# Cross-attention on one core: softmax sums taken by ScalarE's accumulator, head by head, instead of by VectorE

### What is the reference?

```python
q = heads(x @ to_q_w)                       # x: 8 x 512 x 640
k, v = heads(ctx @ to_k_w), heads(ctx @ to_v_w)   # ctx: 8 x 77 x 1024
s = einsum('bhqd,bhkd->bhqk', q, k) / sqrt(32)
p = softmax(s, axis=-1)
out = merge(einsum('bhqk,bhkd->bhqd', p, v)) @ to_out_w + to_out_b + x
```

### Which lines change?

Each exponential of 616 columns becomes eight of 77 columns, one for each row group and head, and each writes the sum of its own exponentials to its column of `ssum` through ScalarE's accumulator output. Only the eighth signals. VectorE's sum and the semaphore behind it are taken out; the reciprocal waits for the exponentials.

```diff
-        exp_done, sum_done, rec_done = sem("exp_done"), sem("sum_done"), sem("rec_done")
+        exp_done, rec_done = sem("exp_done"), sem("rec_done")
...
             def exponentials(u, i):
-                p = half_prob(u, i).rearrange("p (n c) -> p n c", n=TT)[:, :, 0:PAIR]
+                p = heads(half_prob(u, i))
                 act.wait_ge(sub_done, 2 * u + i + 1)
-                nc.scalar.activation(p, p, ACT.Exp, scale=SCALE).then_inc(exp_done, 1)
+                for n in range(TT):
+                    for e in range(2):
+                        row = i * 8 + n * 2 + e
+                        done = nc.scalar.activation(p[:, n, e, :], p[:, n, e, :], ACT.Exp, scale=SCALE,
+                                                    accum_out=ssum[:, row:row + 1])
+                done.then_inc(exp_done, 1)
...
             def inverse_sums(u, i):
                 rows = rows8(ssum, i)
                 dve.wait_ge(exp_done, 2 * u + i + 1)
-                nc.vector.reduce_sum(rows, heads(half_prob(u, i)), AXIS_X).then_inc(sum_done, 1)
-                dve.wait_ge(sum_done, 2 * u + i + 1)
                 nc.vector.reciprocal(rows, rows).then_inc(rec_done, 1)
```

### What does the profiler show before the change?

The page is one execution under the profiler, slowest core; times in us unless marked ns, Lnnn a source line. Parts: engine busy times, 40 slices in busy tenths (PEclk is TensorE's granted clock), DMA queues, the critical chain, the costliest instruction groups (busy, mean ns, idle before and its releaser), DMA issues.

```text
span 534.7 us, 13809 instructions
## 1 busy us (share of the span) xinstructions
PE 491.3 (92%) x6033; PEld 417.3 (78%) x6033; DVE 373.5 (70%) x575; ACT 159.8 (30%) x263; POOL 154.3 (29%) x131
## 2 busy tenths in 40 slices
PE   8999798289942999999999999999999999999798
PEld 8999797178832888888888888888888888888686
DVE  5646137078817578888888888888887887888712
ACT  6636112133313123323323323333223322222100
POOL 0000413044324233334324334333333332222200
PEclk9999999669967899999999999999999999999899
DMA  8656422221144324343234324522352432211332
GB/s 307 250 188 233 135 65 56 71 56 49 50 135 138 110 72 116 103 103 107 88 101 119 106 72 113 139 70 87 103 134 72 122 98 63 81 41 40 87 133 98
DMA packets 48809, 57.60 MB, mean 108 GB/s; under 512 B 18342, under 2 KB 29166, under 8 KB 48750
## 3 DMA queue, kind: packets, MB, share of 16 engines
q1 hardware_dynamic: 48750, 56.73, 36.1%
HBM read 41.48 MB, written 15.22 MB: 106 GB/s over the span
## 4 chain that ended last, share of the span: by engine, by line
PE 78%; SPq 9%; DMA 6%; DVE 3%; ACT 2%; issue 2%; POOL 1%; DVEq 0%
PE psum L609 49%; PE psum L636 13%; PE psum L657 9%; PE psum L581 6%; SPq L247 5%; SPq L227 3%; DMA k_scratch<-arena 2%; PE psum L601 2%; DMA v_scratch<-io 1%; DMA work<-wo 1%; DMA work<-wk 1%; DVE arena L467 1%; DVE work L492 1%; POOL arena L360 1%; DMA xstage<-xT 1%
## 5 line engine op out<-in xcount | busy, mean ns | idle before, releaser
L609 PE MATMUL psum<-arena 128*128 128x512 f32 (+1 forms) x1215 | 292.2, 394 | 9.1 <-POOL arena L360 6.4
L609 PEld LDWEIGHTS psum<-arena 128*128 128x128 f32 x1215 | 227.1, 192 | 53.8 <-POOL arena L360 6.7
L349 POOL TENSOR_TENSOR work<-work,ssum 128x616 f32<-128x616 f32 x80 | 98.2, 1228 | 233.9 <-DVE ssum L500 233.9
L407 ACT ACTIVATE work<-work 128x616 f32<-128x616 f32 x80 | 57.7, 721 | 176.5 <-DVE work L492 176.5
L636 PE MATMUL psum<-arena 128*128 128x308 f32 x480 | 86.8, 317 | 18.9 <-DVE work L492 15.9
L498 DVE TENSOR_REDUCE ssum<-work 128x8 f32<-128x616 f32 x80 | 63.6, 795 | 49.0 <-ACT work L407 47.5
L636 PEld LDWEIGHTS psum<-arena 128*128 128x128 f32 x480 | 73.5, 191 | 30.4 <-issue 20.7
L467 DVE TENSOR_TENSOR arena<-psum,arena 128x512 fp32r<-128x512 f32 (+1 forms) x90 | 58.1, 650 | 44.7 <-ACT arena L411 26.0
L509 DVE STREAM_TRANSPOSE work<-work 128x640 f32<-128x640 f32 x80 | 67.0, 838 | 16.3 <-PE psum L657 16.3
L657 PE MATMUL psum<-work,arena 32*32 32x128 f32 x3840 | 60.1, 282 | 10.6 <-DMA arena<-v_scratch 10.6
L490 DVE TENSOR_REDUCE smax<-psum 128x8 f32<-128x616 f32 x80 | 62.9, 786 | 6.1 <-PE psum L636 6.1
(11 more groups left out here) (22 smaller groups left out, 98.7 us busy)
## 6 DMA issues: line engine op xcount, KB each, us to landing
xstage<-xT SPq DMA_DIRECT2D x37, 256.0 KB, 3.9
io<-xT SPq DMA_DIRECT2D x35, 256.0 KB, 4.1
outT<-io SPq DMA_DIRECT2D x35, 256.0 KB, 2.6
arena<-v_scratch SPq DMA_DIRECT2D x84, 40.0 KB
k_scratch<-arena SPq DMA_DIRECT2D x4, 770.0 KB, 7.5
arena<-k_scratch SPq DMA_DIRECT2D x160, 19.2 KB, 2.1
work<-wk SPq DMA_DIRECT2D x8, 320.0 KB, 4.4
work<-wv SPq DMA_DIRECT2D x8, 320.0 KB, 4.9
```

Source lines behind the costliest of these rows:

```text
L349: nc.gpsimd.tensor_tensor(p, p, rows8(ssum, i).unsqueeze(3).broadcast_to([P, TT, 2, KEYS]), ALU.mult).then_inc(norm_done, 1)
L407: nc.scalar.activation(p, p, ACT.Exp, scale=SCALE).then_inc(exp_done, 1)
L609: last = nc.tensor.matmul(psum[:, bank, cols], w[:, a, k, m * P:(m + 1) * P], moving[:, c, k, cols], start=(k == 0 and i == 0), stop=(k == ...
```

### How long did it take before?

| what | value |
|---|---|
| time, median of 3 | 536.16 us (535.1 to 538.33) |
| profiled execution: time, span | 536.46 us, 534.7 us |
| busy: TensorE, VectorE, ScalarE, GpSimd | 491.3, 373.5, 159.8, 154.3 us |
| mean granted TensorE clock | 0.959 of full speed |
| exponential (L407), 128x616, x80 | 57.7 us busy, 721 ns each |
| sum (L498), 128x616, x80 | 63.6 us busy, 795 ns each |
| copy of the queries (L411), 128x512, x40 | 23.9 us busy, 598 ns each |
| chain that ended last | TensorE 78% |

### What was expected?

The VectorE-ScalarE loop was to bound the kernel: 6.8 + 2E with E = 2.4 us gives 11.6 us a unit, 1.45 us more, over some 38 units 55 us: 591 us. Predicted 590 us, 8 in 10 between 540 and 650.

### What happened to the run time?

The kernel now needs 4.9% more time.

The kernel after takes 562.79 us (median of 4, 562.12 to 562.89) against 536.25 us before: a ratio of 1.0486 over the executions of both, 95% interval 1.0459 to 1.0512 (the two medians divided give 1.0495). The profiled execution took 562.87 us with a span of 561.1 us.

The account below looks back on a forecast made before the run.

Parts of the forecast that it names:

- Which loop takes over: Steady unit: the loop through VectorE and ScalarE, 6.8 + 2E, overtakes TensorE when eight exponentials take E = 1.7 us.
- the price of one head: ScalarE, one 77-column exponential with its sum read out of the accumulator: estimated 0.30 us, so 2.4 us for eight.
- the fast rival: ScalarE: eight exponentials overlap, E = 1.2 us, sums almost free, 530 us; faster by over 1% was given 0.08.
- the rest of the loop: VectorE-ScalarE loop apart from its two sets of eight exponentials: 6.8 us a unit.
- the whole 2.03 us: Loop before, from exponential to the subtraction of the queries: 2.03 us taken out, E + 0.66 us put in.
- the forecast's own sum: Loop length a unit: 10.16 - 0.46 - 2.03 + 0.66 - 1.55 + 2E = 6.8 + 2E us.
- its 38 units: Some 38 units, each 1.45 us longer, were to add 55 us to the kernel.
- The forecast's time at 0.40 us a head: Whole kernel if each head's exponential and sum cost 0.40 us on ScalarE: 655 us.
- The way to the other side: ScalarE: eight exponentials in 1.2 us, loop far below TensorE, 530 us; faster by over 1% was given 0.08.

### Why the direction was right and the size wrong

**Main cause.** Each unit has a loop in which VectorE and ScalarE wait for each other in turn: shift of half 0, its exponentials, copy and low part of the queries, shift of half 1, its exponentials, reciprocal, output, transpose, and again. Before, TensorE set the unit at 10.16 us and this loop hid just under it: VectorE stood 0.46 us a unit for TensorE ahead of the transpose. Splitting each exponential of 0.72 us into eight put 1.38 us in its place (0.16 us a head), and the reads of the accumulator made that 2.12 us (0.25 us a head); what left the loop was VectorE's sum of 0.80 us. The loop came to 10.76 us and sets the unit now: 30 steady units at 0.60 us more are 18.0 of the 26.4 us. With the same instructions and only VectorE's order changed, so that it subtracts the maximum of half 1 while ScalarE makes the exponentials of half 0, the unit is 10.16 us and the kernel 539.3 us in place of 562.8. The same order in the kernel before gave 535.0 us, 0.3% less than without it, so it is not the order by itself that gave the 23.5 us.

**Which loop takes over: right.** The prediction said that the VectorE-ScalarE loop would overtake TensorE once eight exponentials take more than 1.7 us. They take 2.1 us; the chain of waits, 78% TensorE before, is 38% VectorE and 32% ScalarE after, and over a steady unit it has no TensorE in it. Where exactly the loop overtakes, no run measured.

**The step that failed: the price of one head.** It was put at 0.30 us, 2.4 us for eight; it is 0.25 us, 2.12 us for eight. The estimate took the full 0.25 us of a 77-column exponential and set 0.05 us on top for the read. But here consecutive instructions of ScalarE overlap: the rows read 255 ns for the exponential and 187 ns for the read, together 0.44 us, and the next head starts after 0.25 us. Without reads, exponentials of 254 ns follow each other after 0.16 us. The forecast had a row that showed overlap, and used it only for the fast rival. It read that row as six copies of 640 columns within 3.74 us, 0.62 us each; one by one, only three of the six have 640 columns, and the other three have 512:

```profile
42.70 0.73 ACT L384 ACTIVATE arena<-work 128x640 fp32r<-128x640 f32 x1
43.33 0.72 ACT L384 ACTIVATE arena<-work 128x640 fp32r<-128x640 f32 x1
...
44.59 0.62 ACT L384 ACTIVATE arena<-work 128x512 fp32r<-128x512 f32 x1
```

The pace of 0.63 us for rows of 0.73 us stands, an overlap of 0.10 us. The Trainium skill, "ScalarE: Activation LUTs", section "What ACT_TABLE_LOAD costs", states that back-to-back ACTIVATEs overlap by about 93 ns; the traces here agree, with 254 - 160 = 94 ns for exponentials of 77 columns.

**A second, smaller miss: the rest of the loop.** The sum had 6.8 us beside the exponentials; by the trace it is 10.76 - 2 x 2.12 = 6.5 us. The copy of the queries on ScalarE also starts before the last read has ended, so it adds 0.51 us to the eight exponentials where 0.66 was put. From the start of VectorE's output to the start of its transpose it was 1.17 us before and is 0.62, so 0.55 us went where the sum took off only the wait of 0.46. The forecast also called that wait the only one for TensorE in the loop; the 0.25 us ahead of the low part of the queries was another, as the copy had itself stood 0.68 us for TensorE, but the sum took it out with the whole 2.03 us and lost nothing by it.

**Why such small misses halved the answer.** The loop was forecast at 11.6 us and is 10.76, so the forecast was 8% too long. Only what the loop has above TensorE's 10.16 us costs time, and that excess went from 1.45 to 0.60 us. With 2.12 us for the eight, the forecast's own sum would have given 11.04 us and, over its 38 units, 33 us more in place of 55; with 6.5 us for the rest as well, 23 us. Measured were 26.5 us: 18.0 in the 30 steady units, 7.7 ahead of them and 0.7 behind. The forecast's time at 0.40 us a head, 655 us, is also a slip: the same sum gives 652.

**What the sum on VectorE was worth: little, as the loop had it.** One exponential of 616 columns with one accumulator and no sums on VectorE (so without the sum of each head) took 534.6 us, a ratio of 0.9952: VectorE's sums, 63.6 us of busy time before, went, and TensorE's 10.16 us stayed. The way to the other side that the forecast named, eight exponentials in 1.2 us and 530 us in all, failed on both terms: even without reads eight took 1.38 us, and with exponential and read at 0.84 us together the time was still 534.6 us.

**Reads against sums: the smaller part of the loss.** Splitting alone, with VectorE's sums kept, took 552.0 us and 10.53 us a unit, some 15 of the 26.5 us. Going from there to the change adds the other 10.8 us, 0.23 us a unit, though it trades 0.80 us of sum for only 0.74 us of reads (2.12 - 1.38) in each half. In half 1 that shortens the way from the first exponential to the reciprocal from 2.23 to 2.14 us. In half 0 it lengthens the way from the first exponential to the low part of the queries from 2.36 to 2.63 us: with the split alone the queries' copy ran on ScalarE during VectorE's sum, and with the reads VectorE waits for it behind them.

**What stays open.** With VectorE reordered in both, the kernel after still takes 4.3 us more than the kernel before (539.3 against 535.0). The only trace of the former is of its fastest execution, at 536.35 us, where the steady unit is the same; so most of the 4.3 us, and whether they lie outside the steady units, is not shown. Nor was the 7.7 us ahead of the steady units traced to its waits; that is more than 0.60 us for each of the units there.

### What carries over to other kernels?

Before moving work to an engine with idle time, find the loop in which the engines wait for each other and ask whether the moved work stands in it: some 100 us more on ScalarE cost 26.5 us in one order of VectorE and 4.3 us in another. Price short instructions back to back by the distance between their starts, not by their rows, and when a loop rises past another engine's limit, take the range from the excess, where an error of 8% in the loop became a factor of two. Splitting a wide instruction to get sums by group can cost more than the sums it saves: here 0.72 us became 1.38 us before any accumulator was read and 2.12 us with the reads, 1.40 us more for a sum of 0.80 us.

### What was not expected of the hardware?

An accumulator output is an instruction of its own, with a row of 187 ns, but behind an exponential it lengthens the distance to the next by only 0.09 us (0.16 to 0.25 us). Behind the exponential of 616 columns it starts 304.38 - 303.75 = 0.63 us after the exponential's start, 0.09 us before its row ends.
